# Edge stage: seven gather buffers instead of three

### What does this kernel compute?

```
m[e]   = relu(A[src[e]] + B[dst[e]]) * w[e]        # 768 features, w[e] from the edge attributes
agg[n] = sum of m[e] over all edges e with dst[e] == n
out    = layernorm(mlp(agg) + relu(h))             # w's sum enters through the bias of msg_W2
```

### Which lines change?

`AHEAD` goes from 3 to 7. The ring's first three buffers stay where they were in `G`; the other four are the halves of `cnt` and of `tmp`. `cnt` (edge counts) has had its last reader by then; `tmp` has been stored to DRAM, which the first gather already waited for, and it is written again only after the last tile.

```diff
-AHEAD = 3
+AHEAD = 7
...
+        hA = [g(8448, D), g(9216, D), g(9984, D), cnt[:, 0], cnt[:, 1], tmp[:, 0], tmp[:, 1]]
...
-        hA = g(8448, AHEAD, D)
...
                 if n >= AHEAD:
                     pool.wait_ge(gsum_here, n - AHEAD + 1)
                 of = bass.IndirectOffsetOnAxis(ap=slots_i[:, n, 0:1], axis=0)
-                pool.indirect_dma_start(hA[:, n % AHEAD], None, d["hA"], of).then_inc(hA_here[n % AHEAD], 16)
+                pool.indirect_dma_start(hA[n % AHEAD], None, d["hA"], of).then_inc(hA_here[n % AHEAD], 16)
...
                 dve.wait_ge(hA_here[n % AHEAD], 16 * (n // AHEAD + 1))
-                dve.tensor_tensor(two(gsum[:, m, 0:D]), ps[:, other + 2 * m:other + 2 * m + 2, 0:HALF], two(hA[:, n % AHEAD]),
+                dve.tensor_tensor(two(gsum[:, m, 0:D]), ps[:, other + 2 * m:other + 2 * m + 2, 0:HALF], two(hA[n % AHEAD]),
                                   ALU.add).then_inc(gsum_here, 1)
```

### What does the profiler show before the change?

One profiled execution on the slowest core, in us unless ns is written; L12 is line 12 of the kernel. 1 busy time (PEld: TensorE's weight loads), 2 busy tenths in 40 slices (PEclk: granted clock), 3 DMA queues, 4 the chain that ended last, 5 costly groups with the idle time before them and its releaser, 6 DMA issues.

```text
span 1286.4 us, 16684 instructions
## 1 busy us (share of the span) xinstructions
PE 1146.9 (89%) x5604; PEld 948.2 (74%) x5604; DVE 812.0 (63%) x1240; ACT 562.7 (44%) x644; POOL 422.3 (33%) x311
## 2 busy tenths in 40 slices
PE   5788998999989989999988999799999958898896
PEld 3468978676779886767777898699689955554685
DVE  7995725999954258999665544542377555666455
ACT  2244324777733247777432244442133334444331
POOL 3420000898910007989200387600100024444100
PEclk9999999999999998999999898997999979999998
DMA  6327537333235364331322150052996546677340
GB/s 208 120 88 249 169 98 215 81 99 98 49 123 170 125 186 109 99 98 50 126 86 86 38 175 26 2 159 74 5 160 197 184 144 216 211 226 234 132 132 25
DMA packets 74371, 163.16 MB, mean 127 GB/s; under 512 B 26082, under 2 KB 31920, under 8 KB 74160
## 3 DMA queue, kind: packets, MB, share of 16 engines
q1 hardware_dynamic: 44704, 121.10, 31.2%
q0 software_dynamic: 8912, 33.96, 8.5%
q10 hardware_dynamic: 20688, 7.18, 5.2%
HBM read 151.85 MB, written 8.18 MB: 124 GB/s over the span
## 4 chain that ended last, share of the span: by engine, by line
PE 67%; DVE 12%; DMA 9%; ACT 5%; issue 4%; POOL 1%; SPq 1%; ACTq 0%; DVEq 0%; POOLq 0%
PE ps L1467 31%; PE ps L1628 12%; DMA G<-hA_rows,codes 7%; PE ps L1616 7%; PE ps L1726 3%; PE ps L1527 3%; PE ps L1600 2%; PE ps L1680 2%; DVE G L1371 2%; PE ps L1517 1%; DMA G<-in_L_gnn_query_embs 1%; DMA raw<-in_weights 1%; PE ps L1787 1%; DVE wlo L967 1%; ACT thi L700 1%
## 5 line engine op out<-in xcount | busy, mean ns | idle before, releaser
L967 DVE TENSOR_TENSOR wlo<-raw,whi 128x1536 fp32r<-128x1536 f32 x108 | 189.3, 1758 | 165.7 <-ACT whi L689 164.9
L689 ACT ACTIVATE whi<-raw 128x1536 fp32r<-128x1536 f32 x108 | 160.3, 1486 | 220.2 <-PE ps L1467 185.1
L1119 DVE TENSOR_TENSOR G<-ps,G 128x768 f32<-128x768 f32 x256 | 241.5, 957 | 21.4 <-ACT ps L806 10.9
L629 POOL TENSOR_TENSOR raw<-G 128x768 f32<-128x768 f32 x128 | 233.2, 1823 | 59.7 <-DVE G L1119 30.7
L806 ACT ACTIVATE ps<-ps 128x768 f32<-128x768 f32 x256 | 203.2, 795 | 60.2 <-PE ps L1616 59.8
L1616 PE MATMUL ps<-R 128*128 128x384 f32 x512 | 203.8, 482 | 11.2 <-DVE G L1119 7.8
L1628 PE MATMUL ps<-raw,cst 128*128 128x384 f32 x512 | 208.1, 490 | 2.7 <-ACT raw L800 1.4
L1467 PE MATMUL ps<-whi,thi 128*128 128x384 f32 x672 | 173.5, 339 | 17.0 <-DVE tlo L981 9.4
L1467 PE MATMUL ps<-whi,tlo 128*128 128x384 f32 x672 | 172.5, 337 | 0.0
L1467 PE MATMUL ps<-wlo,thi 128*128 128x384 f32 x672 | 172.5, 337 | 0.0
L1616 PEld LDWEIGHTS ps<-R 128*128 128x128 f32 x512 | 97.6, 194 | 82.1 <-DVE G L1119 11.4
(11 more groups left out here) (198 smaller groups left out, 1326.3 us busy)
## 6 DMA issues: line engine op xcount, KB each, us to landing
raw<-in_weights SPq DMA_DIRECT2D x108, 768.0 KB, 4.4
G<-in_L_gnn_query_embs SPq DMA_DIRECT2D x64, 192.0 KB, 4.9
R<-qg_parts SPq DMA_DIRECT2D x32, 192.0 KB, 3.8
R<-hg_parts SPq DMA_DIRECT2D x24, 192.0 KB, 3.0
G<-slot_dst SPq DMA_DIRECT2D x23, 192.0 KB, 3.8
G<-in_edge_attr_T SPq DMA_DIRECT2D x22, 147.0 KB
G<-in_query_T SPq DMA_DIRECT2D x2, 768.0 KB, 5.2
qg_parts<-R ACTq DMA_DIRECT2D x2, 768.0 KB, 6.9
```

Of the source, the lines that this page charges most:

```text
L629: pool.tensor_tensor(psumm[:, s], prod[:, k % 4, 0], prod[:, k % 4, 1], ALU.add).then_inc(sum_done[s], 1)
L689: act.activation(whi[:, p % PIECES], raw[:, p % PIECES], ACT.Copy).then_inc(w_hi, 1)
L967: dve.tensor_tensor(wlo[:, p % PIECES], raw[:, p % PIECES], whi[:, p % PIECES], ALU.subtract).then_inc(w_lo, 1)
L1119: dve.tensor_tensor(two(prod[:, k % 4, a]), slot(k, a), two(qrep[:, s, a]), ALU.mult).then_inc(mul_done[turn_of(k, a)[0]], 1)
```

### What were the times without the change?

| | |
|---|---|
| time, median of 3 runs | 1286.51 us (1284.61 to 1291.88) |
| the profiled execution | 1288.27 us, span 1286.4 us |
| TensorE products busy | 1146.9 us (89%) |
| VectorE busy | 812.0 us (63%) |
| ScalarE busy | 562.7 us (44%) |
| GpSimd busy | 422.3 us (33%) |
| granted TensorE clock, mean | 0.961 |
| edge stage, first to last add | 1058.1 to 1202.9 us |

### Did it help?

The edit saved 2.5% of the run time.

| | before | after |
|---|---|---|
| time, median | 1287.28 us (4 runs, 1284.61 to 1291.88) | 1256.03 us (4 runs, 1251.02 to 1258.6) |
| ratio to before, 95% interval | | 0.9749 [0.9706, 0.9791] |
| span of the profiled execution | 1286.4 us | 1255.2 us |
| first gather to first add | 22.1 us | 21.9 us |
| first to last add | 144.8 us | 112.5 us |

The kernel became faster by 31 us, 2.5%. The edge stage accounts for all of it: 144.8 - 112.5 = 32.3 us, while the rest of the program was 1.1 us longer between the two profiled executions.

What follows compares the result with a forecast made beforehand. The prediction took the edge stage to be bound by gather latency through a ring of three buffers. 26 us less from a pace of 1.74 us a tile, 1 us given back: 1286.5 - 25 = 1261.5 us, range 1251 to 1275 us.

Steps and rivals of the forecast that it cites:

- The ring binds before: Edge stage: three gather buffers set the pace, 5.96 us for three tiles, 1.99 us a tile, 4.73 us of it transfer.
- With seven buffers the ring no longer binds: Edge stage: the same 5.96 us would allow 0.85 us a tile, a landing of 8.2 us still 1.4 us.
- The new pace, put at 1.74 us a tile: Edge stage with seven buffers: 1.74 us a tile in place of 2.13, over 68 steps 26 us less.
- three limits near 1.6 us: Edge stage: TensorE's products 1.63 us apart, gathers' queue at most 1.58 us a tile, VectorE's add and two comparisons.
- 1 us given back for an earlier collision of the gathers with the placing of hB: Just before the edge stage: four more gathers land beside the transfers that place hB, costing 1 us.
- The rest shifts forward unchanged: After the edge stage: what follows needs its sums, so it moves forward unchanged by the 25 us saved.
- The other side, gathers that already run at what their queue can deliver: Edge stage: landings come later, pace stays 2.13 us, ending near 1290 us; within half a per cent 0.05, slower 0.02.

### Why was the prediction right, and which term was off?

The main cause: before, three buffers let only three gathers be under way, and each took 4.7 us in the median from issue to landing, so the edge stage ran at the latency of a loop of add, issue and landing, 2.13 us a tile; with more gathers under way it runs at TensorE's own work, 1.645 us a tile. The number that shows it: with all seven buffers in their new places and only the refill put back to three tiles behind, the kernel took 1290.63 us beside 1290.18 us for the kernel before, a ratio of 1.0002 [0.9973, 1.0031]; with the refill seven behind the ratio is 0.9749 [0.9706, 0.9791].

- **The ring binds before: right.** The forecast took a loop of 5.96 us for three tiles, 1.99 us a tile, from one place in the timeline, beside an average of 2.13 us; there 4.73 us passed from a gather's issue to the add that reads it, while over the stage's timeline it was 5.2 us in the mean. With half of TensorE's scatter products left out and three buffers, the stage took 148.9 us, no less than the 144.8 us of before. TensorE, busy for 128 of 146 us of the stage, was not what held it.
- **With seven buffers the ring no longer binds: right.** The chain of waits in the stage went from 61.7% gathers in flight to 99.8% TensorE. A fourth buffer alone already brought the stage to 118.1 us, 26.7 of the 32.3 us gained, and what it lacked to seven came from the last six tiles.
- **The new pace, put at 1.74 us a tile: too slow, this is the term that was mis-sized.** It measured 112.5 / 68 = 1.654 us. The forecast had three limits near 1.6 us and added 0.11 us because they would not mesh; no row stood behind the 0.11. Only one of them, TensorE with 1.645 us, is there. VectorE, which the forecast took to be close to 1.6 us, ran at 1.25 us a tile once half the scatter was left out. The queue's 1.58 us came from charging all of its 109 us to the gathers; they are 69 x 0.393 = 27.1 of its 33.96 MB, and in the stage of the changed kernel, where the queue carries gathers alone, it took 65.3% of 112 us for 62 gathers, 1.18 us each. With only one limit there is nothing to mesh with, and TensorE's products of one kind start evenly, at 1129.36, 1131.01 and 1132.66 us. The next limit is not far off, though: with the other loads of the stage the transfer engines were busy for 0.84 of it, about 1.38 us a tile.
- **1 us given back for an earlier collision of the gathers with the placing of hB: not there.** From the first gather to the first add the kernel took 22.1 us before and 21.9 us after, although seven gathers instead of three fall into that time.
- **The rest shifts forward unchanged: right.** From the last add to the end it took 83.5 us before and 83.8 us after.
- **The other side, gathers that already run at what their queue can deliver: not so.** In the stage the transfers moved 222 GB/s before and 274 GB/s after, and the median landing hardly moved, 4.7 to 4.8 us. With seven buffers and half of the scatter left out they moved 304 GB/s, and a landing took 5.8 us.

The sum: the 32.3 us of the stage in place of the forecast's 26, less the 0.1 us that the parts around the stage changed by and the 1.0 us by which the profiled execution came to its first gather later, gives the 31.2 us between the two spans.

The page "DMA: Bandwidth & Descriptors" of the Trainium skill (section "Anatomy of one DMA — SWDGE (gpsimd) path") gives a transfer issued from GpSimd about 2.0 us plus its bytes over 436 GB/s; an estimate by it for 393 kB is 2.9 us, and a ring of three would then need (0.96 + 0.27 + 2.9) / 3 = 1.38 us a tile, so it would not have bound at all. The trace does not agree: these indirect gathers of 128 rows landed 4.7 us after their issue in the median and 3.8 us at the least, and the measurement decides.

### What carries over to other kernels?

Size a ring by the loop that reuses it: reader, issue and landing together, divided by the buffers, has to lie below the work per step of the busiest engine, with room for the late landings and not only the median. Here 6.0 us over 1.645 us asked for four buffers, which held the pace until the last six tiles; the rest of the seven took care of the late landings there, up to 9.3 us with four buffers and 8.0 us with seven. Where an engine seems to wait for another that is itself fed by the ring, read the chain of waits over the stage, not the row that names the last releaser; and before adding anything for limits that lie close together, check that each of them is charged with its own work alone.

### What did the runs show that was not expected?

- TensorE's granted clock in the stage, a mean over stretches at 2.4 and at 1.2 GHz, was 0.83 with three buffers and half the scatter (busy 104.4 of 146 us) and 0.97 in the kernel before (busy 127.9 of 146 us). That the run with half the scatter was 0.3% slower than before and not equal is left open: the clock differs, and its landings were 4.9 us in the median against 4.7.
- In the changed kernel the granted clock was 0.53, mostly 1.2 GHz, between 1057.3 and 1064.3 us, after TensorE had sat idle for 12.9 us, and 1.00, 2.4 GHz, in the next 20 us. The first three steps of the stage took 5.5 us (adds from 1058.86 to 1064.35 us) where the later pace gives 4.9.
- Kernels that are the same up to the first gather came to it at 1031.8 to 1042.9 us in their profiled executions, 11 us apart. For a change of one stage, the stage's own first and last rows are the sharper measure.
